# Storing split q and k in stack order, with their duplicates, for a three-load stack

### What does this kernel compute?

```python
# layer 0, B=32, S=128, D=128, N_HEAD=16, HEAD_DIM=8
x = _ln(src) * (1.0 + scale) + shift              # scale, shift from the timestep
q = (x @ Wq + bq).reshape(B, S, N_HEAD, HEAD_DIM).transpose(0, 2, 1, 3)
k = (x @ Wk + bk).reshape(B, S, N_HEAD, HEAD_DIM).transpose(0, 2, 1, 3)
v = (x @ Wv + bv).reshape(B, S, N_HEAD, HEAD_DIM).transpose(0, 2, 1, 3)
scores = jnp.einsum('bhqd,bhkd->bhqk', q / math.sqrt(HEAD_DIM), k)
scores = scores + attention_bias                  # (32, 16, 128, 128) float32
scores = jnp.where(src_mask, -jnp.inf, scores)
ctx = softmax(scores) @ v
x = x + (ctx @ Wo + bo)
x = x + _gelu2(_ln(x) * g2 + beta2 @ W1 + b1) @ W2 + b2   # abridged
# layer 1: layer norm, norm over the tokens, style; softmax router, top 2 of 8 experts;
# out = x + sum over the two experts of gate * (relu(h @ w1 + b1) @ w2 + b2)
```

### What does the change do?

The scratch tensor now has, for each pair, all 8 slots of q and all 8 of k, with the duplicates. Each of the 128 rows of a part is stored 512 bytes long into its slot; q's parts are repeated by a broadcast source (slots 0 to 2 part 0, 3 to 5 part 1, 6 and 7 part 2), k's three parts are stored in three groups. That is six stores of 192 or 128 KB, 1 MB for a pair in place of 384 KB. A stack's rows now run with the head dimension outside and the slot inside, for q and k alike, so that one load fills all 128 rows of `q_st` and two loads of 64 rows fill `k_st`; the bytes loaded are the same 1 MB. In an even slot SyncE now issues the bias before the stack.

```diff
+ROW_ST = 8 * 2 * P
+SLOT_ST = P * 2 * P
+STORES, LOADS = 6, 3
-        part_scr = nc.dram_tensor("part_scr", (2, 6, P, 2 * P), BF16, kind="Internal").ap()
+        part_scr = nc.dram_tensor("part_scr", (2, 2, 8, SLOT_ST), BF16, kind="Internal").ap()
+            def slots_of(r, half, s0, n):
+                return bass.AP(tensor=part_scr.tensor, offset=((2 * r + half) * 8 + s0) * SLOT_ST,
+                               ap=[[2 * P, P], [SLOT_ST, n], [1, 2 * P]])
+            def rows_of(r, half, x0, n):
+                return bass.AP(tensor=part_scr.tensor, offset=(2 * r + half) * 8 * SLOT_ST + x0 * ROW_ST,
+                               ap=[[ROW_ST, n], [SLOT_ST, 8], [1, ROW_ST]])
             def store_parts(j):
-                for half in range(2):
-                    sp.dma_start(part_scr[j.ring(2), 3 * half:3 * half + 3].rearrange("a p t -> p a t"),
-                                 qk_p[:, :, half, :]).then_inc(parts_stored, 16)
+                for part, s0, n in ((0, 0, 3), (1, 3, 3), (2, 6, 2)):
+                    sp.dma_start(slots_of(r, 0, s0, n),
+                                 qk_p[:, part:part + 1, 0, :].broadcast_to((P, n, 2 * P))).then_inc(parts_stored, 16)
+                for s0, n in ((0, 3), (3, 3), (6, 2)):
+                    sp.dma_start(slots_of(r, 1, s0, n), qk_p[:, 0:n, 1, :]).then_inc(parts_stored, 16)
             def load_stack(j):
-                base = r * 6 * PART
+                sp.dma_start(q_st[:, r].rearrange("p a t -> p (a t)"),
+                             rows_of(r, 0, 0, 2 * HD)).then_inc(stack_loaded[r], 16)
                 for hh in range(2):
-                    for s0, n_sl in ((0, 3), (3, 3), (6, 2)):
-                        rows = slice(64 * hh + HD * s0, 64 * hh + HD * (s0 + n_sl))
-                        q_src = bass.AP(tensor=part_scr.tensor, offset=base + Q_PART[s0] * PART + hh * 64 * 2 * P,
-                                        ap=[[0, n_sl], [8 * 2 * P, HD], [1, 8 * 2 * P]])
-                        k_src = bass.AP(tensor=part_scr.tensor, offset=base + 3 * PART + hh * 64 * 2 * P,
-                                        ap=[[PART, n_sl], [8 * 2 * P, HD], [1, 8 * 2 * P]])
-                        sp.dma_start(q_st[rows, r].rearrange("p a t -> p (a t)"), q_src).then_inc(stack_loaded[r], 16)
-                        sp.dma_start(k_st[rows, r, hh].rearrange("p a t -> p (a t)"), k_src).then_inc(stack_loaded[r], 16)
+                    rows = slice(64 * hh, 64 * hh + 64)
+                    sp.dma_start(k_st[rows, r, hh].rearrange("p a t -> p (a t)"), rows_of(r, 1, HD * hh, HD)).then_inc(
+                        stack_loaded[r], 16)
             def slot(s):
...
-                if not s.odd:
-                    if s.pair(2):
-                        load_stack(s.pair(2))
-                if s.batch(-2) and not (isinstance(s.i, int) and s.batch(-2).v < 2):
+                if s.batch(-2) and s.batch(-2).v >= 2:
                     load_bias(s.batch(-2))
+                if not s.odd and s.pair(2):
+                    load_stack(s.pair(2))
                 if s.odd and s.pair(3):
                     store_parts(s.pair(3))
```

More of the change, by code:

```diff
@@ L32 @@
 TOPK = 2
-Q_PART = [0, 0, 0, 1, 1, 1, 2, 2]
-K_PART = [0, 1, 2, 0, 1, 2, 0, 1]
+ROW_ST = 8 * 2 * P
+SLOT_ST = P * 2 * P
+STORES, LOADS = 6, 3
 BK = 64 + NCH
@@ L325, in build @@
         N_C, N_E, N_W = 3, 2 + 2 * E, 8
-        PART = P * 2 * P
         w_now = [score[:, r].rearrange("p h t -> p (h t)")[:, 0:EXPERT] for r in range(4)]
@@ L374, in load_bias @@
                         bias_loaded[n.ring(4)], 16)
+            def slots_of(r, half, s0, n):
[4 more added lines that the diff above has]
+                               ap=[[ROW_ST, n], [SLOT_ST, 8], [1, ROW_ST]])
             def store_parts(j):
-                if not isinstance(j.v, int) or j.v >= 2:
-                    sp.wait_ge(stack_loaded[j.ring(2)], 16 * 12 * (j.turn(2)))
@@ L380, in store_parts @@
-                settle(sp, j)
+                r = j.ring(2)
+                if j.v >= 2:
+                    sp.wait_ge(stack_loaded[r], 16 * LOADS * j.turn(2))
                 sp.wait_ge(v_part, 4 * (j.v + 1))
-                settle(sp, j)
-                for half in range(2):
-                    sp.dma_start(part_scr[j.ring(2), 3 * half:3 * half + 3].rearrange("a p t -> p a t"),
-                                 qk_p[:, :, half, :]).then_inc(parts_stored, 16)
+                for part, s0, n in ((0, 0, 3), (1, 3, 3), (2, 6, 2)):
+                    sp.dma_start(slots_of(r, 0, s0, n),
+                                 qk_p[:, part:part + 1, 0, :].broadcast_to((P, n, 2 * P))).then_inc(parts_stored, 16)
@@ L387, in load_stack @@
+                for s0, n in ((0, 3), (3, 3), (6, 2)):
+                    sp.dma_start(slots_of(r, 1, s0, n), qk_p[:, 0:n, 1, :]).then_inc(parts_stored, 16)
             def load_stack(j):
                 r = j.ring(2)
-                sp.wait_ge(parts_stored, 32 * (j.v + 1))
-                settle(sp, j)
+                sp.wait_ge(parts_stored, 16 * STORES * (j.v + 1))
                 wait(sp, p_s, 8 * (j.v - 1))
-                settle(sp, j)
-                base = r * 6 * PART
+                sp.dma_start(q_st[:, r].rearrange("p a t -> p (a t)"),
+                             rows_of(r, 0, 0, 2 * HD)).then_inc(stack_loaded[r], 16)
@@ L684, in slot @@
                     act.wait_ge(a_qk, 2 * j.v + 2)
-                    wait(act, parts_stored, 32 * j.v)
+                    wait(act, parts_stored, 16 * STORES * j.v)
                     nc.scalar.activation(qk_p[:, 0].rearrange("p a t -> p (a t)"), qk_f[:], ACT.Copy).then_inc(a_part, 1)
@@ L1254, in scores @@
                 if c == 0:
-                    pe.wait_ge(stack_loaded[j_r], 16 * 12 * (n.turn(4) + 1))
+                    pe.wait_ge(stack_loaded[j_r], 16 * LOADS * (n.turn(4) + 1))
                     pe.wait_ge(a_mask, n.turn(2) + 1)
```

### What does the profiler show before the change?

How to read it: one execution, slowest core, us unless ns; L and a number is a source line. 1 busy time by engine, 2 the same in 40 slices (tenths; PEclk the granted TensorE clock), 3 DMA queues, 4 the chain that set the end, 5 groups by cost and what they waited for, 6 DMA issues and landing times.

```text
span 722.9 us, 15717 instructions
## 1 busy us (share of the span) xinstructions
PE 517.9 (72%) x4316; PEld 412.7 (57%) x4316; DVE 472.3 (65%) x2638; ACT 336.0 (46%) x926; POOL 360.4 (50%) x434
## 2 busy tenths in 40 slices
PE   1446774959587696696867957878625999999940
PEld 1224553736365464474645745556515999999840
DVE  5535755759496696876957868569873655655525
ACT  2214433435253353443534535335423887887830
POOL 5022524437365474664645746457661555546530
PEclk9997978889798899988988989699956999999975
DMA  8326384855535645446355444450012222222229
GB/s 207 105 75 161 94 221 110 230 154 163 156 102 146 142 133 151 116 140 172 94 149 137 132 142 119 126 157 18 17 55 52 69 74 63 72 72 67 66 67 293
DMA packets 129566, 87.04 MB, mean 120 GB/s; under 512 B 11978, under 2 KB 122008, under 8 KB 129480
## 3 DMA queue, kind: packets, MB, share of 16 engines
q1 hardware_dynamic: 124632, 76.96, 39.9%
q0 software_dynamic: 4416, 8.87, 4.1%
q10 hardware_dynamic: 432, 0.21, 0.1%
HBM read 68.34 MB, written 18.19 MB: 120 GB/s over the span
## 4 chain that ended last, share of the span: by engine, by line
SPq 42%; DMA 23%; PE 13%; DVE 8%; issue 7%; ACT 3%; POOL 2%; DVEq 1%; POOLq 0%; ACTq 0%
SPq L372 21%; DMA part_scr<-qk_p 9%; SPq L401 8%; SPq L402 8%; DMA score<-in_bias_dram 6%; DMA y_scr<-y_g,dest_i 5%; PE s_ps L1418 5%; PE m L1431 4%; SPq L384 3%; DVE score L880 1%; POOL y_scr L595 1%; DMA score<-y_scr 1%; PE t_ps L1273 1%; SPq L474 1%; DVE resid L1209 1%
## 5 line engine op out<-in xcount | busy, mean ns | idle before, releaser
L880 DVE CUSTOM_DVE_ANT_0 score<-s_ps,score 128x128 f32<-128x128 f32 x512 | 133.2, 280 | 137.7 <-DMA score<-in_bias_dram 100.4
L516 POOL TENSOR_TENSOR score<-score,top 128x512 f32<-128x512 f32 x128 | 133.9, 1049 | 35.0 <-DVE top L880 34.4
L1259 PE MATMUL s_ps<-mask_b,ident_b 128*128 128x512 bf16 x128 | 55.5, 434 | 108.1 <-DMA k_st<-part_scr 91.6
L595 POOL DMA_INDIRECT y_scr<-y_g,dest_i x72 | 77.2, 1073 | 78.3 <-ACT y_g L764 57.0
L644 ACT ACTIVATE prob<-t_ps 128x512 f32<-128x512 f32 x128 | 75.9, 593 | 31.2 <-PE t_ps L1273 31.1
L1273 PE MATMUL t_ps<-ident_r,score 128*128 128x128 f32 x512 | 88.2, 298 | 1.7 <-DVE gamma L854 1.7
L1418 PE MATMUL s_ps<-h_mt,score 128*128 128x128 f32 x576 | 78.9, 281 | 4.9 <-ACT h_mt L750 4.9
L756 ACT ACTIVATE hid<-s_ps,score 128x128 f32<-128x128 f32 x288 | 81.9, 374 | 0.1
L1259 PEld LDWEIGHTS s_ps<-mask_b,ident_b 128*128 128x128 bf16 x128 | 13.4, 104 | 111.8 <-DMA k_st<-part_scr 95.1
L1431 PE MATMUL m<-score,hid 128*128 128x128 f32 x576 | 76.4, 276 | 0.7 <-ACT hid L756 0.7
L1180 DVE COPY score<-w_e 128x1156 f32 x72 | 55.4, 770 | 32.1 <-issue 31.9
(11 more groups left out here) (195 smaller groups left out, 1103.7 us busy)
## 6 DMA issues: line engine op xcount, KB each, us to landing
score<-in_bias_dram SPq DMA_DIRECT2D x64, 512.0 KB, 9.7
part_scr<-qk_p SPq DMA_DIRECT2D x32, 192.0 KB
q_st<-part_scr SPq DMA_DIRECT2D x64, 96.0 KB
k_st<-part_scr SPq DMA_DIRECT2D x64, 96.0 KB
rows_in<-rows_scr SPq DMA_DIRECT2D x72, 69.0 KB, 1.9
w_e<-in_exp_w_dram SPq DMA_DIRECT2D x16, 256.0 KB, 4.6
score<-y_scr SPq DMA_DIRECT2D x6, 512.0 KB, 6.9
x_in<-in_x_dram SPq DMA_DIRECT2D x16, 128.0 KB
```

The source lines that it names most:

```text
L516: nc.gpsimd.tensor_tensor(sl, sl, top[:, n.ring(2), 4 * c:4 * c + 4].unsqueeze(2).broadcast_to((P, 4, P)), ALU.subtract).then_inc(g_sub, 1)
L595: nc.gpsimd.indirect_dma_start(y_scr[:, :], bass.IndirectOffsetOnAxis(ap=dest_i[:, n.ring(4):n.ring(4) + 1], axis=0), y_g[:, n.ring(4)], N ...
L880: ins = nc.vector.tensor_tensor_reduce(score[:, n.ring(4), h, :], s_ps[c % 2][:, k * P:(k + 1) * P], score[:, n.ring(4), h, :], 1.0, -3.4e ...
L1259: mm(ps[:, :], ident_b[:], mask_b[:, j_r, b].unsqueeze(1).broadcast_to((P, 4, P)), start=True, stop=False, skip_group_check=True)
```

### How long did it take before?

| what | value |
|---|---|
| time, median of 3 runs | 731.21 us (725.65 to 734.6) |
| the profiled execution | 724.62 us, span 722.9 us |
| busy, PE / DVE / ACT / POOL | 517.9 / 472.3 / 336.0 / 360.4 us |
| queue q1 (SyncE's transfers) | 124632 packets, 76.96 MB, 39.9% of 16 engines |
| chain that ended last | SPq 42%, DMA 23%, PE 13%, DVE 8% |
| waits of SyncE's queue for the stored parts (L401) | 50.7 us in 16 waits, longest 7.2 us |

### What happened to the run time?

The kernel now needs 13.4% less time.

The changed kernel takes 632.52 us (median of 4 runs, 627.14 to 634.45) against 728.7 us for the kernel before, a ratio of 0.866 with a 95% interval of 0.8575 to 0.8745. The profiled execution has a span of 628.7 us, 94.2 us less than the 722.9 us before.

What follows compares the result with a forecast made beforehand. The prediction took SyncE's one DMA queue in the attention stage as the limit: 5.6 us less a pair over 16 pairs, some 90 us, less a little for start-up and expert weights, leaves 88 us: 643 us, range 622 to 682.

Steps and rivals of the forecast that it cites:

- SyncE's one queue bounds the scores: Attention stage: SyncE's one DMA queue is the limit; TensorE's 91.6 us and VectorE's 100.4 us idle are largely the same microseconds.
- The small loads run on few engines: Stack loads: twelve small loads use 0.22 of sixteen DMA engines, 67 GB/s; the bias waits behind; 64 and 128 rows reach all.
- Nine issues of 0.71 us taken away: SyncE's queue: nine of a pair's twelve load issues go, saving 6.4 us; four added store issues cost about 3 us.
- The bias ahead of the stack: SyncE's issue order: bias before the stack covers the flight of the stores; no separate size given.
- A period of about 23 us: Attention pairs: queue falls below VectorE's 22.4 us and TensorE's 22.0; period 5.6 us less, some 90 us over 16 pairs.
- start-up and the expert weights: Start-up and expert weights sharing the queue: a little taken off the some 90 us gain, leaving 88 us.
- The way to the other side: Wide loads spread no better, 0.65 MB more costs 5.4 us a pair: 765 us; slower by over 2% given 0.02.

### Why the prediction came out where it did

**The cause.** The time falls because the loads of the stack, the 128 rows of q and k parts that the scores multiply, run on many DMA engines and no longer on about three. With the changed kernel's stores and order kept and its stack loaded by twelve transfers, the kernel took 628.7 us when each transfer covered all 128 or 64 rows, and 724.7 us when each covered 24 or 16 rows with an outer dimension of 3 or 2. The only other difference is the size of a row's piece (1024 and 4096 bytes), and by the rates worked out below the larger pieces of the slow kernel move faster. In the later half of the loads' issue the share of the sixteen DMA engines was 0.76 in the first and 0.21 in the second. The outer dimension of the source and the number of rows that a load writes change together here, so the runs don't say which of the two sets the spread.

Why a narrow load holds up everything behind it can be worked out from the windows. Late in the issue of twelve narrow loads, 82 GB/s at a share of 0.21 is 82 / (16 x 0.21) = 24.4 GB/s for each busy engine; early in that of twelve wide loads, with pieces of 512 and 1024 bytes, it was 280 GB/s at 0.99, or 17.7 GB/s each. Twelve narrow loads put 12 x 8 rows x 4096 bytes = 393 KB on the busiest engine, which takes 16.1 us. Its sixteenth of the 2.1 MB bias, 0.39 MB stores and 0.13 MB x is 164 KB, or 9.3 us. The sum of 25.4 us is an estimate for the kernel before with its order changed and nothing else, which measured 26.1 to 26.9 us a pair. With the new stores of 1.05 MB the sum is 27.7 us, and the twelve narrow loads with these stores measured 28.3 to 28.4. That all twelve loads share the same two or three engines is inferred, as the trace shows only the mean over sixteen.

The packets of the three kernels, with three loads, twelve wide and twelve narrow, fit this spread:

```profile
DMA packets 151068, 97.50 MB, mean 155 GB/s; under 512 B 13002, under 2 KB 143512, under 8 KB 150984
```

```profile
DMA packets 164894, 97.53 MB, mean 156 GB/s; under 512 B 14538, under 2 KB 161432, under 8 KB 164808
```

```profile
DMA packets 151070, 97.53 MB, mean 136 GB/s; under 512 B 13002, under 2 KB 143512, under 8 KB 150984
```

No piece of a stack's row is under 512 bytes. If a load adds one small packet for each engine that it uses, three more loads of q on 16 engines and six more of k on 8 add 96 small packets a pair, and 16 x 96 = 1536 is 14538 - 13002. Narrow loads on 3, 3 and 2 engines, four times over, make 32 a pair, as many as the three loads with 16 + 8 + 8, and the count is 13002 in both. That a load adds such a packet for each engine is inferred from these counts.

The Trainium skill has a rule for this on its page "DMA: Bandwidth & Descriptors", in the section "Rules for kernel authors": the number of engines k "is set by the APs' slowest non-size-1 dim", and an outermost dimension of c below 16 confines a transfer to at most c engines. The trace agrees: sources with 3 or 2 outside gave a share of 0.20 to 0.22, 3.2 to 3.5 engines' worth, a little above three. By the same rule the two loads of `k_st`, with 8 outside, would still run on 8 engines, and the small packets counted above agree.

**Step by step.**

- *SyncE's one queue bounds the scores, and TensorE's 91.6 us of waiting for the stack and VectorE's 100.4 us for the bias are largely the same.* Right: TensorE's wait for the stack fell to 17.2 us, VectorE's wait for the bias vanished, and the span fell by 94.2 us, not by the sum of both.
- *The small loads run on few engines, and the bias waits behind them.* Right: twelve wide loads took 628.7 us and twelve narrow ones 724.7 us, and from 140 us on the two bias loads behind narrow loads took 7.33 us or more to issue in all pairs but one, behind wide ones at most 1.32 us.
- *Nine issues of 0.71 us taken away, 6.4 us a pair, help to bring the queue below the engines.* Wrong as a cause. With twelve wide loads, all the issues back, the kernel took 628.7 us against 632.5 with three. What had filled the queue was the bias held back behind the small loads: its four loads took 13.60 us to issue before and 3.94 after.
- *The bias ahead of the stack covers the flight of the stores.* It does, but the changed kernel doesn't need it. With the order put back the queue's waits for the stored parts were 28.6 us in place of 9.1, and the kernel took 632.6 us, the same time. It is worth something only where the loads are narrow: alone in the kernel before it gave 36.5 us.
- *A period of about 23 us, 5.6 us less than before.* Both periods were taken too short, and by luck the two errors nearly cancel. From the stores of one pair to those of the next, eight pairs of the changed kernel took 24.0 us each and nine of the kernel before 29.2 us each, where 28.67 was read from one pair:

```profile
151.02 1.48 SPq L393 DMA_DIRECT2D part_scr<-qk_p  x3
...
343.29 1.47 SPq L393 DMA_DIRECT2D part_scr<-qk_p  x3
```

```profile
191.86 2.28 SPq L384 DMA_DIRECT2D part_scr<-qk_p  x2
...
454.83 2.29 SPq L384 DMA_DIRECT2D part_scr<-qk_p  x2
```

  So a pair of this middle stretch became 5.2 us shorter in place of 5.6. In the changed kernel's pair of 24.12 us VectorE is at work for 22.96 us; that it sets the new pace is read from this share, and no run here changes VectorE's work.

- *Something to be taken off for start-up and the expert weights.* The wrong sign. Pairs that shared the queue with the expert weights were the slowest before, 136.71 - 104.89 = 31.8 and 169.27 - 136.71 = 32.6 us:

```profile
104.89 0.78 SPq L401 DMA_DIRECT2D q_st<-part_scr  x1
```

```profile
136.71 0.71 SPq L401 DMA_DIRECT2D q_st<-part_scr  x1
```

```profile
169.27 0.71 SPq L401 DMA_DIRECT2D q_st<-part_scr  x1
```

After, the pairs among which the same weights go out took 24.6 and 24.5 us, from one even slot's bias to the next:

```profile
82.88 1.69 SPq L372 DMA_DIRECT2D score<-in_bias_dram  x2
...
107.47 3.04 SPq L372 DMA_DIRECT2D score<-in_bias_dram  x2
...
131.96 1.55 SPq L372 DMA_DIRECT2D score<-in_bias_dram  x2
```

  That is 7 to 8 us a pair in place of the 5.6 that was reckoned, and the first scores start 7.5 us sooner. This too goes with the wide loads: the first score matmul starts at 38.1 us with twelve wide loads and at 47.7 us with twelve narrow ones.

- *The way to the other side: wide loads fail, and the extra 0.65 MB of stores slow the queue.* Half of it is real. Where the loads stay narrow and the bias goes first, replacing the two old stores by the six new ones took the kernel from 692.8 to 724.7 us, 31.9 us, or 2 us a pair. These two kernels differ in the scratch layout as well, so the part of the extra bytes alone is argued from the estimate above and not isolated. With wide loads the engines have room: the share over a pair is 0.79.

So 643 us was 10 us too high. Of this, 2.5 us lie in the base, 731.2 us where the prediction started and 728.7 us in the comparison; the rest is a gain of 96.2 us (94.2 us between the profiled executions) where 88 us was forecast. The stretch of the scores gained 87.9 us: steady pairs gained less than was reckoned and the pairs beside the expert weights more. The 7.5 us at the start came on top. The main mechanism, loads on few engines with the bias waiting behind them, was right; the fewer issues and the new order, which the forecast counted as well, gave nothing once the loads were wide.

### What carries over to other kernels?

Before counting the issues of a queue, read the share of the DMA engines while each kind of transfer is issued. Here a share near 0.2, with transfers being issued all the while, meant that their shape kept them on a few engines, and the later transfers on that queue waited. A low share by itself says nothing: with twelve wide loads it was also 0.21 from 212.0 to 218.4 us, when SyncE had nothing to issue. A source with 16 or 8 as its outermost dimension in place of 3 or 2 paid here, although it needs 0.65 MB more stored for each pair. A change of order that hides a wait is worth its price only while the queue is the limit; with the limit gone, it measured nothing here.

### What did the runs show of the hardware that was not expected?

- Cutting the wide loads into pieces of 1024 bytes in place of 4096 cost nothing: 159960 packets on SyncE's queue in place of 146136, and 628.7 us in place of 632.5.
- The time of a DMA issue can tell of the transfers ahead of it. The two bias loads after the stack took 1.07 to 1.32 us to issue behind twelve wide loads. Behind twelve narrow ones they took 8.40 to 9.97 us in four pairs between 183 and 300 us, and 1.88 us in a fifth, so a short issue doesn't show that the engines keep up.
- A busy DMA engine moved about 24 GB/s on rows of 4096 bytes and about 18 GB/s where most pieces were of 512 and 1024 bytes. Both are estimates, from 82 GB/s at a share of 0.21 and 280 GB/s at 0.99, and the share is no strict count of engines.
